# Adding the attention mask by a TensorE product into the score bank instead of by GpSimd into the bias

**Profiler page.** How to read it: one execution, slowest core, us unless ns; L and a number is a source line. 1 busy time by engine, 2 the same in 40 slices (tenths; PEclk the granted TensorE clock), 3 DMA queues, 4 the chain that set the end, 5 groups by cost and what they waited for, 6 DMA issues and landing times.

```text
span 5591.9 us, 69881 instructions
## 1 busy us (share of the span) xinstructions
PE 4848.9 (87%) x18472; PEld 2890.6 (52%) x18472; DVE 4072.7 (73%) x7532; ACT 2506.2 (45%) x4651; POOL 2497.0 (45%) x1164
## 2 busy tenths in 40 slices
PE   7976888989898988889898988989898988989898
PEld 3432364655546464645546464645546464645546
DVE  8962958676776858686786858686776858686776
ACT  0012535445453635445453635445453635445453
POOL 0001554544445454544445454544545454544445
PEclk9986999999999999999999999999999999999999
DMA  3234535435353535444353535434353535444352
GB/s 120 107 89 114 158 104 152 133 112 155 93 156 110 159 104 156 130 113 154 95 154 108 161 104 149 136 109 151 100 155 108 161 104 148 136 114 153 95 155 87
DMA packets 541061, 712.84 MB, mean 127 GB/s; under 512 B 45600, under 2 KB 257872, under 8 KB 540592
## 3 DMA queue, kind: packets, MB, share of 16 engines
q1 hardware_dynamic: 523728, 674.35, 40.7%
q10 hardware_dynamic: 16896, 33.56, 1.6%
HBM read 537.42 MB, written 35.72 MB: 102 GB/s over the span
## 4 chain that ended last, share of the span: by engine, by line
issue 39%; POOL 21%; PE 18%; DVE 6%; DMA 3%; SPq 2%; ACT 1%; POOLq 0%; DVEq 0%; ACTq 0%
POOL prob L631 8%; POOL w L620 6%; PE bank L911 5%; PE bank L832 5%; POOL stack L620 3%; PE bank L877 3%; PE bank L902 3%; DMA prob<-in_fside_Bx16xSxS 3%; PE bank L926 2%; POOL rstd L625 2%; SPq L526 2%; POOL xin L654 1%; POOL res L680 1%; POOL res L665 1%; DVE prob L1076 1%
## 5 line engine op out<-in xcount | busy, mean ns | idle before, releaser
L631 POOL TENSOR_TENSOR prob<-prob,mask_add 128x1024 f32<-128x1024 f32 x520 | 1174.7, 2274 | 396.8 <-DMA prob<-in_fside_Bx16xSxS 396.3
L620 POOL TENSOR_TENSOR w<-w_raw,w 128x1024 fp32r<-128x1024 f32 x243 | 621.2, 2556 | 1147.3 <-ACT w L691 1147.3
L911 PE MATMUL bank<-probT,Vg 128*32 128x512 f32 x2048 | 1064.5, 604 | 0.0
L700 ACT ACTIVATE prob<-prob,low 128x512 f32<-128x512 f32 x1024 | 733.4, 716 | 393.7 <-DVE low L1088 391.5
L1076 DVE TENSOR_SCALAR prob<-prob,inv 128x512 f32<-128x512 f32 x1024 | 777.7, 765 | 1.1
L712 ACT ACTIVATE probT<-bank 128x512 f32<-128x512 f32 x1024 | 602.2, 588 | 335.6 <-PE bank L926 333.2
L1088 DVE CUSTOM_DVE_ANT_0 prob<-bank,prob 128x512 f32<-128x512 f32 x1024 | 691.4, 675 | 3.5
L902 PEld LDWEIGHTS bank<-stack 128*128 128x128 f32 x1024 | 195.6, 192 | 958.3 <-DVE low L1088 575.0
L902 PE MATMUL bank<-stack 128*128 128x512 f32 x1024 | 507.3, 498 | 208.7 <-DVE low L1088 189.0
L620 POOL TENSOR_TENSOR stack<-V,stack 128x1024 fp32r<-128x1024 f32 x145 | 347.8, 2403 | 751.0 <-ACT stack L691 751.0
L926 PE MATMUL bank<-ident,prob 128*128 128x128 f32 x4096 | 624.3, 275 | 41.1 <-DVE prob L1076 36.6
(11 more groups left out here) (177 smaller groups left out, 6783.9 us busy)
## 6 DMA issues: line engine op xcount, KB each, us to landing
prob<-in_fside_Bx16xSxS SPq DMA_DIRECT2D x520, 512.0 KB, 4.5
stack<-parts SPq DMA_DIRECT2D x1024, 128.0 KB, 3.1
V<-in_L_cond_W SPq DMA_DIRECT2D x256, 256.0 KB, 4.4
w_raw<-in_L_cond_W SPq DMA_DIRECT2D x256, 256.0 KB, 3.0
xin<-x SPq DMA_DIRECT2D x17, 1024.0 KB, 5.6
w_raw<-in_L_cond_Wv SPq DMA_DIRECT2D x68, 256.0 KB, 2.8
field<-in_x SPq DMA_DIRECT2D x16, 1024.0 KB, 5.3
x<-total ACTq DMA_DIRECT2D x16, 1024.0 KB, 5.9
```

Source lines behind the costliest of these rows:

```text
L620: pool.tensor_tensor(w[s][:, 1, :], w_raw[s], w[s][:, 0, :].bitcast(F32), ALU.subtract).then_inc(w_lo[s], 1)
L631: pool.tensor_tensor(half, half, mask_add[:, 2 * h:2 * h + 2, :], ALU.add).then_inc(bias_masked, 1)
L700: act.activation(prob[j][:, qb, :], prob[j][:, qb, :], ACT.Exp, bias=low[:, mm % 16:mm % 16 + 1], scale=-1.0, accum_out=total[:, mm % 16:m ...
L911: t.matmul(context[DH * j:DH * (j + 1), :], Vg[:, j, kb, :], probT[:, kb, :], start=kb == 0, stop=kb == TB - 1, tile_position=(0, DH * j)) ...
```

**Old kernel.**

- time, median of 3 runs (lowest, highest): 5588.02 us (5585.41, 5589.33)
- profiled execution's own time, its span: 5593.7 us, 5591.9 us
- TensorE matmul busy: 4848.9 us (87%)
- VectorE busy: 4072.7 us (73%)
- ScalarE busy: 2506.2 us (45%)
- GpSimd busy: 2497.0 us (45%)
- GpSimd's mask additions (L631), 520 of them: 1174.7 us
- VectorE's scaling of a block (L1076), 1024 of them: min / median / max: 468 / 483 / 4710 ns
- mean granted TensorE clock: 0.946 of full speed

**Computes.**

```
scores = (q @ k.T) / sqrt(32) + attention_bias[b, h]      # 512 x 512
scores = where(src_mask[b], -inf, scores)                 # written here as + mask * -3.0e38
probs  = softmax(scores, axis=-1)
ctx    = probs @ v                                        # 512 x 32
```

**Patch.** For each score block TensorE issues a second product after the first one, into the same bank and in the same accumulation: a 128 x 128 identity in bf16 as the stationary operand and the block's 512 columns of `mask_add` as the moving one. GpSimd's additions and their semaphore are gone; VectorE waits for the transfer of the bias instead. GpSimd copies the identity once, at the start, to bf16, and TensorE waits once per batch for the mask to be converted.

```diff
+        eye = sb("mask_eye", [P, P], BF16)
...
-                def add_mask(b, g, j, halves=(0, 1)):
-                    for h in halves:
-                        pool.wait_ge(bias_in[j][h], 16 * (4 * b + g + 1))
-                        half = prob[j][:, 2 * h:2 * h + 2, :]
-                        pool.tensor_tensor(half, half, mask_add[:, 2 * h:2 * h + 2, :], ALU.add).then_inc(bias_masked, 1)
-
                 def group(b, g):
                     split_lo(0, ITEMS[0] * b + W0_QK + g + 2)
-                    add_mask(b, g + 1, 0)
-                    for j in (1, 2, 3):
-                        add_mask(b, g + 1, j)
+
+                pool.wait_ge(keep["ident_in"], 16)
+                pool.tensor_copy(eye[:], ident[:]).then_inc(eye_ready, 1)
...
-                pool.wait_ge(mask_ready, 1 + START)
-                for j in range(HG):
-                    add_mask(0, 0, j)
...
-                    pool.wait_ge(mask_ready, b + 2 + START)
                     for f in range(8, NF):
                         split_lo(*chunk_item(b, f // 4, f % 4))
-                        add_mask(b + 1, 0, (f - 8) // 2, (f % 2,))
...
-                    t.matmul(score[mm % 2][:], stack[:, j, 0, qb * P:(qb + 1) * P], stack[:, j, 1, :], start=True, stop=True) \
-                        .then_inc(score_full, 1)
+                    t.matmul(score[mm % 2][:], stack[:, j, 0, qb * P:(qb + 1) * P], stack[:, j, 1, :], start=True, stop=False)
+                    t.matmul(score[mm % 2][:], eye[:], mask_add[:, qb, :], start=False, stop=True).then_inc(score_full, 1)
...
+                t.wait_ge(eye_ready, 1)
...
                 with t.Fori(0, B) as b:
+                    t.wait_ge(mask_ready, b + 1 + START)
...
                     v.wait_ge(mask_in, 16 * (b + 1))
-                    v.wait_ge(bias_masked, 32 * b + START)
                     v.tensor_scalar(mask_add[:], mask8[:], MASKED, None, ALU.mult).then_inc(mask_ready, 1)
...
                     v.wait_ge(score_full, 16 * n + i + 1)
                     if i % 2 == 0:
-                        v.wait_ge(bias_masked, 8 * n + i // 2 + 1 + START)
+                        v.wait_ge(bias_in[i % 16 // 4][i % 4 // 2], 16 * (n + 1 + i // 16))
```

**Predicted.** TensorE was taken to set the attention stage's pace: 5588 + 225 (added product) - 80 (attention idle time) - 60 (late feed-forward) = 5673 us; predicted 5670 us, range 5590 to 5735, with 0.84 for slower by over 0.2%.

**Effect.** Run time went up by 0.75%.

| | before | after |
|---|---|---|
| time, median (lowest, highest) | 5588.68 us (5585.41, 5590.20), 4 runs | 5630.21 us (5626.34, 5633.92), 4 runs |
| ratio, 95% interval | | 1.0075 (1.0058 to 1.0092) |
| profiled execution, span | 5591.9 us | 5630.0 us |
| TensorE busy | 4848.9 us | 5036.8 us |
| VectorE busy | 4072.7 us | 3568.4 us |

The change costs 41.5 us. It takes 1197 us of busy time from GpSimd and 504 us from VectorE, which has as many operations as before (7532); it gives 1024 more products to TensorE.

A forecast was written before the change was run, and what follows sets the result against it.

The forecast's parts named there:

- The product lies on TensorE's path: Attention stage: nearly all added 512-column products lie on TensorE's path, 0.22 us each, adding 225 us over 16 batches x 64.
- The identity's weight load hides behind the running product: Attention stage: the identity needs a weight load per block on TensorE, expected to hide behind the running product; no size given.
- At most 6 us of idle time per batch to be had in the attention stage: Attention stage: TensorE busy 127.94 of 134 us; 5 of 6 idle us per batch expected back, 80 us.
- About 4 us a batch back in the late feed-forward stage: Late feed-forward stage: a 2.26 us TensorE wait and 12 slow products, twice per batch; about 4 us back, 60 us.
- VectorE is held until GpSimd's addition ends: Both stages: VectorE's scaling and copies held by GpSimd's additions; an xin operation takes 2.37 us, the prob median is 0.48.
- VectorE's wait moves to the transfer of the bias, which lands earlier: VectorE would wait for the bias transfer, which lands earlier, instead of the mask's sum; no size given.
- The strongest way to the other side: Attention stage: product fills TensorE's lost time before the transposes, costing 0.1 us a block; 5545 us; faster by over 0.2%: 0.11.

The follow-up runs named there:

- run 12: Not a run label: "run" is a verb here; TensorE waited 2.26 us for VectorE and then ran 12 products in 4.29 us.

**Why the prediction was right.**

The main cause of the outcome: TensorE sets the pace of the attention stage, and the added bf16 product of 512 columns lies on that path in nearly its full length, for 210 us (5420.4 us without it, 5630.2 with it). GpSimd's additions cost 170 us in the kernel before. Most of that is not a wait for their result: VectorE's operations that work on SBUF (on-chip memory) alone, when they begin while a GpSimd operation runs, are held until it ends, and TensorE then waits for them. With the additions put back on a tile that nobody reads, 135.5 us of it came back. The difference of the two is the 41.5 us by which the kernel became slower (ratio 1.0075, 1.0058 to 1.0092). The forecast was 5670 us with a range of 5590 to 5735 and 0.84 for slower; 5630.2 was measured. The direction and the two main mechanisms held. What removing the additions gives back was set too low: 80 and 60 us in the two stages, where 93 and 85 were measured.

- **The product lies on TensorE's path, 0.22 us each, 225 us in all.** Held. One block grew from 1.84 to 2.08 us. With the product taken out of the kernel after and nothing put in its place, it ran in 5420.4 us, so the product costs 209.8 us, or 0.205 us a block; with the product put into the kernel before, its additions kept, it ran in 5802.2 us, 212.0 us more. So the term was 15 us too large. The price of one was right: in the profiled executions with and without it the attention stage, from its third score block on, differs by 215.9 us over 992 products, 0.218 us each. The 32 products of the first two blocks of each batch cost nothing: they come ahead of TensorE's wait of about 10 us for VectorE, and the time from the first score product to the third is 10.6 us with and without them. The other 6 us lie between those two executions and the medians; the executions without the product spread from 5415.3 to 5424.1 us. The Trainium skill's page "TensorE: Matmul & The Clock Gate", section "Back-to-back issue gap", gives about 216 ns for an isolated product of 512 columns and a sustained 131 ns in a stream; the trace shows 0.22 us from this product to the next in a dense stream, so the first figure is borne out here and the second is not.
- **The identity's weight load hides behind the running product.** Held: there is no gap ahead of the mask's product that the transposes did not have before (it starts 0.35 us after the score product, they started 0.34 us after it).
- **At most 6 us of idle time per batch to be had in the attention stage, 5 of them back, 80 us.** Held for the idle time: TensorE's fell from 6.1 to 1.5 us a batch (mean of 16). The time lost to the lower granted clock (half of each stretch at 1.2 in place of 2.4 GHz), for which the forecast had nothing here, fell as well, from 3.0 to 2.0 us a batch. The price of the additions in this stage, without the product, is 143.65 - 137.82 = 5.8 us a batch, 93 us.
- **About 4 us a batch back in the late feed-forward stage, 60 us.** This is the term that was mis-sized most: the stage fell from 108.9 to 103.6 us a batch, 85 us. The forecast saw TensorE wait 2.26 us for VectorE and then run 12 products in 4.29 us in place of 2.9, and counted this twice. By these numbers one such wait and its slow set are 3.6 us and two are 7.3, not 4. The trace has two waits a batch in all 16 batches, 1.73 and 2.26 us on average, and both are gone after the change: 4.0 us, 64 us in all, which the idle time before the two groups of products that wait for VectorE's low parts shows too (60.5 and 30.5 us before, 24.2 and 2.8 after). Only the second wait is followed by a slow set, of 4.1 to 4.4 us in 9 of 16 batches. TensorE's idle time in the whole stage fell from 12.9 to 8.9 us a batch, and what the lower granted clock took from 4.8 to 4.2 us. So the waits alone are what the forecast had, and the slow products behind them are the most of what it lacked. Eight additions a batch on a tile that nobody reads, in this stage alone, brought the kernel after from 5630.2 to 5731.7 us and the stage to 109.4 us, and TensorE's waits for the low parts back to 91.3 us in all (91.0 before, 27.0 after).
- **VectorE is held until GpSimd's addition ends.** Held, and shown apart from any wait for the result: with all 520 additions back on a tile that nobody reads, the kernel took 5765.7 us, 135.5 us more than the kernel after. Of the 1024 scalings of a block in the trace of before, 611 overlap no GpSimd operation and take 468 to 491 ns. 314 take over 0.6 us; each of them began while a GpSimd operation ran or at most 43 ns ahead of one, and each ends 0.28 to 0.29 us after the recorded end of such an operation. Another 74 began 70 ns or more ahead of a GpSimd operation, with none running, and take at most 484 ns: a scaling that is under way first is not held. After the change, 48 scalings over 0.6 us are left, beside the splits of weights. The operation that takes the score from the bank keeps its mean, 675 and 676 ns. That agrees with the Trainium skill's page "SBUF — State Buffer", section "Who interferes with whom": VectorE and GpSimd share a pair of ports, an operation that needs it locks it for its whole length and the other blocks fully, and a VectorE operation with at most one input in SBUF, outside the two-port modes, is not touched.
- **VectorE's wait moves to the transfer of the bias, which lands earlier.** Not isolated. With the product in both, additions that VectorE must wait for cost 36 us more than additions that nobody waits for (5802.2 against 5765.7 us). By stages 21.5 us of it lies in attention, 7 in the feed-forward stage and 8 ahead of the first batch. In attention TensorE's waits for other engines and transfers are nearly the same in both, 4.0 and 4.1 us a batch, and the time lost to the lower clock is 4.8 us against 2.9; the two kernels also differ in the product's moving operand (zeros in the one, the mask in the other). Whether the wait causes the lower clock stays open.
- **The strongest way to the other side: the product fills time lost anyway, 0.1 us a block.** It did not come: 0.205 us a block. (The forecast put this case at 5545 us; its own terms give 5588 + 100 - 80 - 60 = 5548.)
- **The time ahead of the loop.** The forecast had nothing for it; it fell by 5.8 us, from 550.6 to 544.8. Here it is the wait for the result that counts: with the eight additions back there on the tile that nobody reads, the first attention stage still began at 544.6 us.

One belief that stood behind the experiments and not behind the forecast did not hold in the measured time: that a TensorE with more work would hide more of VectorE's delays. The additions cost 169.8 us without the product and 172.0 with it. The trace shows why: with the product added to the kernel before, TensorE's waits for other engines and transfers in attention fell by 1.9 us a batch (5.9 to 4.0), and the time lost to the lower clock rose by 1.8 us (3.0 to 4.8).

**What to carry to other kernels.**

Before moving work to TensorE in a stage that TensorE bounds, price it at what a product of its width takes from start to start (0.21 us here for 512 columns in bf16) times the number of blocks, and look for a gap in the start times; a product's recorded duration overlaps its neighbour and shows none. An elementwise operation on GpSimd is not free because GpSimd is idle: compare the minimum and the mean of VectorE's operations on SBUF (468 and 765 ns here). The difference is a sign and not the price: VectorE's busy time fell by 504 us, and the additions had cost 170. The price is in the waits of the engine that sets the pace, and in the lower clock behind them. And when a change has a loss and a gain of like size, run the two halves apart: here each was over four times the net.

**What the runs showed of the hardware.**

- A VectorE operation on SBUF that begins while one of GpSimd's runs can be drawn out by the whole of it: the longest scaling in the kernel before took 4.71 us (median 0.48), beside one GpSimd addition of 4.67 us on `xin` that began 0.24 us ahead of it. The order decides: none of the 74 scalings that began at least 70 ns ahead of GpSimd took over 484 ns.
- An operation of VectorE that takes one operand from the score bank is not held: 378 of its 1024 executions overlapped a GpSimd operation, and the longest took 694 ns against a mean of 675.
- Work on GpSimd whose result nobody reads cost 135.5 us in a kernel of 5630 us, 101.5 of it from 128 of its 520 operations (0.79 us each; 0.09 for the others). In the trace with these 128 alone VectorE's three operations on `xin` stand in a row, each held (2.38, 2.78 and 2.52 us), and TensorE's next product waits behind them.
- The costs of the two halves were additive within 2.2 us in measured time (209.8 and 212.0 us for the product, 169.8 and 172.0 for the additions).
- A bf16 product of 512 columns and an fp32r product of the projections of that width take nearly the same time from start to start in a dense stretch, 0.22 and 0.23 us.
